# A grid of small convolutions on one core: cell (0,3) of both image halves as one stage of eight TensorE tiles, with (1,0) placed between the halves of (0,2)

## What was changed

(0,3) of both halves becomes one stage, which stands in half 0's place; half 1's stage of (0,3) has no jobs left. It has the same four jobs and PSUM banks as one half had before, but its weights are 64 columns wide instead of 128, and a step has eight matmuls of 32 partitions by 64 columns: half 0 writes partitions 0 to 63 of a bank and half 1 partitions 64 to 127. ScalarE and VectorE read four banks instead of eight. Since images of two banks lie side by side in `cell_out`, a transfer of (0,3) takes two images instead of one: SP and POOL each issue 8 transfers of twice the size instead of 16.

The order is written out (`GRID`): (1,0)0 stands between the halves of (0,2), and (1,0)1 behind (0,2)1. Seven half-cells get packs at written places (`PACK_AT`): a pack with place 0 stands ahead of the first bank of the half-cell named, one with place 1 at its end. (2,3)0's pack moves from behind (3,0)0 to ahead of its first bank, and (2,3)1's to ahead of (3,0)1's. `AFTER` has other places for many splits; among them the set of (1,1) moves from (0,1)1 to (1,0)1, and the L3 set of (0,1) from (2,1)0 to (2,3)1.

```diff
+PACK_AT = {(1, 1, 0): (((0, 3, 0), 0), ((0, 3, 0), 0)), (1, 1, 1): (((0, 3, 0), 1), ((0, 3, 0), 1)),
+           (1, 2, 0): (((1, 1, 0), 1), ((1, 1, 1), 0)), (1, 2, 1): (((1, 1, 1), 1), ((1, 2, 0), 0)),
+           (1, 0, 0): (((0, 1, 1), 1),), (1, 0, 1): (((0, 2, 0), 1),), (2, 3, 1): (((3, 0, 1), 0),)}
+GRID = [(0, 0, 0), (0, 0, 1), (0, 1, 0), (0, 1, 1), (0, 2, 0), (1, 0, 0), (0, 2, 1), (1, 0, 1),
+        (0, 3, 0), (0, 3, 1), (1, 1, 0), (1, 1, 1), (1, 2, 0), (1, 2, 1), (2, 0, 0), (2, 0, 1),
+        (1, 3, 0), (1, 3, 1), (2, 1, 0), (2, 1, 1), (2, 2, 0), (2, 2, 1), (3, 0, 0), (3, 0, 1),
+        (2, 3, 0), (2, 3, 1), (3, 1, 0), (3, 1, 1), (3, 2, 0), (3, 2, 1), (3, 3, 0), (3, 3, 1)]
...
+def joint(s):
+
+    return s[0] != "L1" and s[1:] == (0, ROWS - 1)
...
+    if (c, r) == (0, ROWS - 1):
+        return [(t, 2, 2 * Q * b + Q * item_of(r, stream), t) for t in (0, 2)]
...
-        return [("cell", i, b) for i in range(first, first + N_GRID) for b in range(HALVES)]
+        return [("cell", first + ORDER.index((c, r)), b) for c, r, b in GRID]
...
+    return 0 if joint(SETS[st[1]]) and st[2] == 1 else len(jobs_in(*SETS[st[1]][1:]))
...
+            if (c, r, st[2]) in PACK_AT:
+                for which, (at, place) in zip(("early", "late")[2 - len(PACK_AT[c, r, st[2]]):], PACK_AT[c, r, st[2]]):
+                    o = next(o for o in cells[:n][::-1] if SETS[o[1]][1:] + (o[2],) == at)
+                    packed_at.setdefault((o, place if place <= 0 else len(jobs[o]) + 1), []).append((which, st))
+                continue
...
-            bank_no = len(jobs[at]) + 1 if m == n - 1 else 0 if soon else 1
+            bank_no = len(jobs[at]) + 1 if m == n - 1 else 0 if soon or ((c, r) == (2, 3) and st[2] == 0) else 1
...
+                            for o in above:
+                                if n == 0:
+                                    pe.wait_ge(high_done, high_no[jobs[o][t]])
+                                if plane == 1 and steps[n - 1][1] == 0:
+                                    pe.wait_ge(cell_written, emptied[jobs[o][t]][1])
+                            sources = [cell_rows[o[2]][cell_no[o] % 2] for o in above]
                         first = rows + off - 1
-                        last = pe.matmul(bank[jobs[st][t] % BANKS][:, :],
...
+                        m = 2 * Q if both else 4 * Q
+                        for part, source in enumerate(sources):
+                            last = pe.matmul(bank[jobs[st][t] % BANKS][m * part:m * part + m, :],
+                                             home[i][lanes, block_no * m:block_no * m + m],
+                                             source[lanes, first:first + PAIRS, dx:dx + SIDE],
+                                             start=n == 0, stop=n == len(steps) - 1)
```

More of the change, by code:

```diff
@@ L338, in moves @@
                 tc, tr = target(c, r, s)
-                if tc == COLS or tc == 0 or (queue == "pool") != (s == RIGHT):
+                if not jobs[st] or tc == COLS or tc == 0 or (queue == "pool") != (s == RIGHT) or s in copied(c, r):
                     continue
[L341 to L345, removed]
+                quad = places(tc, tr, s)[0][1]
+                for b in range(HALVES) if joint(SETS[i]) else [h]:
+                    goal = inp[b][tr].rearrange("p i e a x -> p i e (a x)")
+                    for image, each, lane, slot in lanes_of(c, r, s, b):
                         for par in range(2):
@@ L349, in moves @@
                             length = 2 * each * STORED * PITCH - par * PITCH
[L350 to L355, removed]
+                            give, take = (v.rearrange("p i e x -> p (i e x)") for v in
+                                          (source[p:p + C, slot:slot + each], goal[d:d + C, image:image + each]))
+                            found.append(((b, slot + each - 1) if joint(SETS[i]) else (h, slot + each - 1), arrival(b, tr, s), give[:, 0:length],
+                                          take[:, par * PITCH:par * PITCH + length]))
+            return [(move[0][1],) + move[1:] for move in sorted(found, key=lambda move: move[0])]
         def copies(st, engine):
@@ L367, in copies @@
                 quad = places(tc, tr, s)[0][1]
[L368 removed]
+                for t, (image, each, p, slot) in enumerate(lanes_of(c, r, s, b)):
                     if COPIED_BY[t] != engine:
@@ L433, in build @@
                 tc, tr = target(c, r, s)
-                signal = arrival(b, tr, s) if tc < COLS else None
-                n = len([m for m in moves(st) + moves(st, "pool") if m[1] is signal])
-                if n:
+                for signal in [arrival(h, tr, s) for h in range(HALVES)] if tc < COLS else []:
+                    n = len([m for m in moves(st) + moves(st, "pool") if m[1] is signal])
+                    if not n:
+                        continue
                     totals[signal.name] = totals.get(signal.name, 0) + 16 * n
@@ L566, in conv_in_place @@
                 entered = (i, b) in entries
-                above = None if entered else next(o for o in halves[b] if SETS[o[1]] == (SETS[i][0], 0, r - 1))
+                both = joint(SETS[i])
+                above = [next(o for o in halves[h] if SETS[o[1]] == (SETS[i][0], 0, r - 1))
+                         for h in (range(HALVES) if both else [b])] if not entered else []
                 steps = products(IN_PLACE)
@@ L979, in cell @@
                 n = cell_no[st]
+                if not jobs[st]:
+                    for bank_no in range(2):
+                        pack(st, bank_no)
+                    return
                 if n >= 2:
```

48 lines of the change are left out of this document (21 added, 27 removed), and 3 rows, old and new, of the table AFTER.

## The program it belongs to

```
x = x + L0_conv(gn(x))      # a 4 x 4 grid of 3x3 convolutions
x = x + L1_conv(gn(x))      # one 3x3 convolution
x = x + L2_gates(gn(x))
x = x + L3_conv(gn(x))      # the same grid with other weights
```

## Where the time went without the edit

| | |
|---|---|
| Time, median of 3 runs | 431.91 us (430.34 to 432.33) |
| The profiled execution's own time | 435.94 us |
| Its span, first to last instruction | 434.1 us |
| Mean granted TensorE clock | 0.98 of full speed |
| Busy share: PE, DVE, ACT, POOL | 93%, 69%, 46%, 47% |
| Matmuls | 5149, each with a weight load |

### Its profile

One profiled execution on the slowest core, in us unless ns is written; L12 is line 12 of the kernel. 1 busy time (PEld: TensorE's weight loads), 2 busy tenths in 40 slices (PEclk: granted clock), 3 DMA queues, 4 the chain that ended last, 5 costly groups with the idle time before them and its releaser, 6 DMA issues.

```text
span 434.1 us, 12447 instructions
## 1 busy us (share of the span) xinstructions
PE 403.1 (93%) x5149; PEld 202.5 (47%) x5149; DVE 301.6 (69%) x563; ACT 199.4 (46%) x307; POOL 205.2 (47%) x384
## 2 busy tenths in 40 slices
PE   8999998989999897985998899999999999997884
PEld 5444444445554444543444455445444554444442
DVE  5789967537975346679587789968645954539684
ACT  7555533545526336465201455533545325347363
POOL 6277657955647433300000267657965594442300
PEclk9999999999999998999798999999999999998999
DMA  6076587868879665520000066588677797551701
GB/s 230 13 248 139 130 189 200 190 129 191 186 148 172 130 143 95 122 43 2 1 2 2 12 175 144 127 201 194 155 152 153 142 182 138 98 98 39 111 2 50
DMA packets 27304, 52.90 MB, mean 122 GB/s; under 512 B 11632, under 2 KB 13296, under 8 KB 27248
## 3 DMA queue, kind: packets, MB, share of 16 engines
q1 hardware_dynamic: 14416, 30.24, 30.8%
q0 software_dynamic: 12544, 21.14, 23.4%
q10 hardware_dynamic: 288, 0.72, 0.4%
HBM read 12.81 MB, written 0.52 MB: 31 GB/s over the span
## 4 chain that ended last, share of the span: by engine, by line
PE 57%; POOL 14%; DMA 11%; DVE 8%; ACT 5%; issue 3%; SPq 0%; DVEq 0%; ACTq 0%
PE bank L554 38%; PE bank L598 18%; POOL inp L534 11%; DMA inp<-cell_out 10%; POOL shifts L524 3%; ACT act_out L787 2%; DVE cell_out L1006 2%; DVE inp L718 1%; DVE inp L973 1%; DMA raw<-weights_in 1%; ACT cell_out L781 1%; ACT inp L718 1%; DVE inp L725 1%; DVE stat L860 1%; PE bank L617 1%
## 5 line engine op out<-in xcount | busy, mean ns | idle before, releaser
L534 POOL DMA_DIRECT2D inp<-cell_out x320 | 169.0, 536 | 142.1 <-DVE cell_out L1006 139.1
L787 ACT ACTIVATE act_out<-bank,bias 128x512 f32<-128x512 f32 x160 | 105.3, 687 | 101.3 <-PE bank L598 58.0
L554 PE MATMUL bank<-inp,w_heavy 128*32 128x512 f16 (+1 forms) x1536 | 139.8, 384 | 4.9 <-DMA inp<-cell_out 2.5
L1006 DVE TENSOR_TENSOR cell_out<-act_out,cell_out 128x512 f16<-128x512 f32 x156 | 107.8, 695 | 51.0 <-ACT act_out L787 47.0
L554 PE MATMUL bank<-inp,w_light 96*32 96x512 f16 (+2 forms) x1440 | 119.4, 395 | 12.8 <-DVE inp L973 10.3
L554 PEld LDWEIGHTS bank<-inp,w_heavy 128*32 128x32 f16 (+1 forms) x1536 | 65.1, 102 | 71.0 <-issue 13.8
L554 PEld LDWEIGHTS bank<-inp,w_light 96*32 96x32 f16 (+2 forms) x1440 | 59.8, 104 | 70.7 <-issue 19.8
L781 ACT ACTIVATE cell_out<-bank,bias 128x512 f16<-128x512 f32 x56 | 38.9, 694 | 87.0 <-PE bank L554 64.6
L598 PE MATMUL bank<-cell_out,w_first 32*128 32x512 f16 x1296 | 72.1, 378 | 0.0
L524 POOL DMA_DIRECT2D shifts<-inp x48 | 29.6, 623 | 59.0 <-DMA inp<-cell_out 58.8
L1000 DVE CAST cell_out<-act_out 128x512 f16<-128x512 f32 x100 | 42.9, 429 | 14.2 <-ACT act_out L787 13.5
(11 more groups left out here) (53 smaller groups left out, 170.1 us busy)
## 6 DMA issues: line engine op xcount, KB each, us to landing
inp<-cell_out SPq DMA_DIRECT2D x96, 72.2 KB, 3.6
inp<-cell_out SPq DMA_DIRECT2D x96, 71.2 KB, 3.8
raw<-weights_in SPq DMA_DIRECT2D x8, 672.0 KB, 5.0
inp<-cell_out POOLq DMA_DIRECT2D x128, 36.1 KB, 3.0
raw<-weights_in SPq DMA_DIRECT2D x8, 576.0 KB, 5.0
inp<-cell_out POOLq DMA_DIRECT2D x128, 35.1 KB, 3.2
shifts<-inp POOLq DMA_DIRECT2D x16, 144.5 KB, 3.1
inp<-cell_out POOLq DMA_DIRECT2D x32, 72.2 KB, 4.4
```

The lines of the kernel that those rows point to most:

```text
L534: pool.dma_start(to, source).then_inc(signal, 16)
L554: last = pe.matmul(bank[j % BANKS][p:p + m, :], home[i][0:rows, w:w + m], source[:, off:off + PAIRS, dx:dx + SIDE], start=n == 0, stop=n = ...
L787: act.activation(act_out[:, n % T_RING, :], bank[j % BANKS][:, :], ACT.Relu, bias=bias[:, col + part[k]:col + part[k] + 1], scale=1.0 / W_ ...
L1006: dve.tensor_tensor(low, t, high, ALU.subtract).then_inc(cell_written, 1)
```

## Expected

TensorE, busy 93% of the span, was taken to bound the kernel. 435.94 - 11.8 (joint stage) + 1.0 (order) - 2.5 (stalls) - 2.0 (tail) = 420.6, less 4.0 offset 416.6; forecast 416 us, range 407 to 425.

## On the chip

Run time went down by 2.6%.

The changed kernel takes 421.84 us (median of 4 executions, 419.25 to 423.77), the kernel before on the same chip 432.12 (430.34 to 433.99): a ratio of 0.974, interval 0.969 to 0.979. A second measurement, on another chip, gives 423.67 against 433.68, ratio 0.978, interval 0.973 to 0.983. That is 10 us less. Ratios leave out executions over 1.5% above the fastest of their kernel; medians take all.

What follows compares the result with a forecast made beforehand.

Steps and rivals of the forecast that it cites:

- The joint stage: Both halves of (0,3) on TensorE: 6.1 us instead of 12.01, saving 5.9 a grid, 11.8 in all.
- The wait for high parts: At the joint stage, TensorE waits for the high parts of (0,2)1: 0.3 us.
- no packing: Rival at the joint stage: eight tiles save nothing, the stage takes 12.0 us, 428 in all; chance 0.06.
- loads in turn: Rival at the joint stage: eight loads follow each other, the stage takes 21.6 us, 447 in all; chance 0.05.
- The new order: (1,0)0 straight behind (0,2)0: stall 0.2 us there, 1.0 lost over two grids, (1,0)0's DOWN stream sent earlier.
- The stalls: Between (0,3) and (2,3): 3.5 of grid 1's 4.83 us come back, grid 2 loses 1.0, net 2.5 gained.
- transfers swallow the gain: Rival behind the joint stage: later landings take half to all of the 11.8 us; 422 to 428, chance 0.17.
- The charge of 1.0 for denser transfers: In grid 2, which had no stall: 1.0 us lost because transfers are denser in less time.
- The tail: From (2,3)0 on: 4.0 us a grid go, but (3,2)0 waits for UP of (2,3)0; 1.0 a grid kept, 2.0 in all.
- The 1.5 priced for low clock at (2,3): At (2,3), run at 1.2 GHz behind 2.50 us of waiting: 1.5 us a grid, to go with earlier packs.
- The offset: Whole kernel: the runs' median lies 4.03 us below the profiled execution's 435.94, so 4.0 is taken off the sum.
- What was to show it: Joint stage near 6.1 us, 93 to 96 from there to (3,0)0's end, no stall over 0.5 at grid 1's (1,1)0.

Runs made afterwards that it cites:

- before_again: The kernel before, without any edit, profiled a second time; that profiled execution took 431.65 us.
- after_again: The changed kernel, without any edit, timed and profiled a second time; 423.67 us, ratio 0.978 to the kernel before.
- old_order: The changed kernel with (0,2) of both halves before (1,0) again and (1,0)'s packs where the rule puts them; 430.26 us, ratio 0.988 to the kernel before.
- no_joint: The changed kernel with (0,3) in two stages of four tiles again; 430.97 us, ratio 0.992 to the kernel before.
- old_tail: The changed kernel with (2,3)'s packs back behind the first evacuation of (3,0); 425.45 us, ratio 0.983 to the kernel before.
- light_raw: The changed kernel with grid 2's weight loads, from the 20th set on, cut to an eighth of their columns; 421.99 us, ratio 0.969 to the kernel before.
- part_order: The changed kernel with each joint step's matmuls as four of half 0, then four of half 1; 425.09 us, ratio 0.977 to the kernel before.

## Afterwards

### Why the prediction was right, and where it was off

Two profiled executions of each kernel (before and before_again, after and after_again), cut at the same starts of stages, with the difference of their means; the forecast's terms are put where they belong (the tail's -1.0 a grid is -2.5 and -1.5 at (2,3), +2.4 ahead of (3,2)0, +0.6 behind it):

| stretch | before us | after us | difference of means | forecast |
|---|---|---|---|---|
| to the start of (0,3), grid 1 | 54.2, 55.5 | 54.8, 55.0 | +0.1 | +0.2 |
| (0,3), grid 1 | 12.1, 12.1 | 6.7, 6.7 | -5.4 | -5.6 |
| to (3,2)0 | 122.6, 118.5 | 116.8, 116.4 | -3.9 | -5.1 |
| (3,2)0 to (3,3)0 | 10.3, 10.3 | 13.3, 11.9 | +2.3 | +0.6 |
| (3,3)0 to (0,3) of grid 2 | 83.6, 81.7 | 81.0, 83.3 | -0.5 | +0.2 |
| (0,3), grid 2 | 12.1, 12.1 | 6.7, 6.7 | -5.4 | -5.6 |
| to (3,2)0 | 117.0, 117.4 | 116.8, 117.7 | 0.0 | -0.6 |
| (3,2)0 to (3,3)0 | 10.3, 10.3 | 11.9, 13.0 | +2.2 | +0.6 |
| (3,3)0 to the end | 12.0, 12.0 | 12.0, 12.1 | 0.0 | 0 |
| sum | 434.1, 429.8 | 420.1, 422.7 | -10.6 | -15.3 |

The direction, the range and the largest term were right. The sum was 4.7 us too large, and two of its steps account for nearly all of that: the stalls and the tail.

- **The joint stage**, "I take 6.1 us": 6.16 where nothing holds it (old_order). The wait for high parts, "0.3", costs 0.55. The argument from loads that overlap and from the burst behind a stall held, and with it the rivals of no packing (0.06) and of loads in turn (0.05) fall. The Trainium skill's figures ("TensorE: Matmul & The Clock Gate", section "Measured speedup vs the span model") led to an estimate of 7.0; the trace doesn't agree: 27 steps of eight tiles take 6.16 us, 27 of four 6.13, under 1% longer and not 16%.
- **The new order.** (1,0)0 waits 0.16 us in grid 1, forecast 0.2. That it brings (1,0)'s DOWN stream in time for (1,1)0 is shown: without it VectorE's pack and TensorE wait for that stream in both grids, and the stalls of old_order, 6.2 and 4.4 us a grid, are larger than those before.
- **The stalls**, "Net 2.5 gained": this is a step that failed, in size. On the two executions forecast and read, grid 1 gives 3.1 back (4.83 to 1.73; forecast 3.5) and grid 2 loses 2.4 (forecast 1.0), net 0.7. Over two executions of each kernel the stalls are 4.83 and 3.01 before, 4.13 and 3.54 after: nothing gained. In no_joint, with order, packs and splits but without the joint stage, there are none; with the joint stage about 3.8 are back (0.6 to 6.2 in nine executions). That is the rival "transfers swallow the gain" (chance 0.17) at a third of the stage's gain, below the half at which the rival begins (by its own terms it adds up to 424 to 430, not 422 to 428). Its reasons against were weak: the issues saved are 16 a grid by the prediction's own count, not 24, and the share is not the same, since the same transfers in less time raise it from 0.71 to 0.75 in no_joint to 0.87 to 0.89. The charge of 1.0 for denser transfers was the right thought, too small. By which mechanism the stalls come back stays open (light_raw above).
- **The tail**, "I take 1.0 a grid": the chain was right (no idle time at (2,3)0; 2.3 to 3.4 us ahead of (3,2)0, set by UP of (2,3)0, with low clock behind), its size not: low clock cost 1.3 to 2.7 at (3,2), and in two stretches of four another 1.4 or more at (3,3)0, which the forecast didn't have. So this is the second step that failed, in size: of the 2.0 forecast nothing was left (31.5 us from (3,0)1 to (3,3)0 against 31.2 before and 31.7 in old_tail). The 1.5 priced for low clock at (2,3) was itself one draw: in before_again the granted clock behind the same 2.50 us of idle time is 1.00, and (2,3)1 waits 0.62 us instead.
- **The offset**, "the runs' median is 4.03 lower, and I take that as an offset", held. Before's profiled execution was 4 us longer than its median by chance (before_again), and a forecast of the median has to leave that out. On the first two profiled executions alone the difference is 14.0 us, near the forecast's 15.3; that is luck, because it contains those 4 us, which the change didn't save.
- **What was to show it.** (3,0)0 begins 93.8 and 94.2 us behind the joint stage and takes 2.1, so it ends at 95.9 and 96.3, at and just over the upper edge of the 93 to 96 named; a stall of 0.60 at (1,1)0 of grid 1, just over the 0.5. The 2.6 us between the grids by which the first two executions differ were in no step, and aren't the change's: the second two differ the other way, 81.7 and 83.3.

Left open: what a single transfer waits for when the engines are 0.87 busy (light_raw cuts only the weights' bytes), why some executions have no stall at that share, and the 0.60 us "issue" at (1,1)0, which came and went between executions.

### What to carry to other kernels

When a stage on the critical engine is shortened, work out the transfers per us behind it anew: here 5.4 us less raised the DMA share from 0.73 to 0.88, and a third to a half of the stage's gain was lost again behind it, in most executions as stalls. A stall or a piece of low clock read from one execution is a draw; before its removal is priced, a second profile is worth its cost. So is one of the changed kernel before two executions are compared stretch by stretch. An idle time that is only moved keeps its price where low clock follows it; a few matmuls of zeros in it, or the late transfer on a second queue, took back more than the move of the pack.

### What the runs showed of the hardware

- 27 steps of eight matmuls of 32 rows by 64 columns took 6.16 us (old_order), 27 steps of four of 32 by 128 took 6.13 (after); in the other order of the same eight, 7.01 for 213 of the 216 matmuls, in grid 2 (part_order).
- Behind 2.53 us of idle time in old_order, grid 1, (3,2) ran at full clock (8.13 us), behind 2.50 in the changed kernel it took 11.15: the same idle time is followed by no low clock or by much of it.
- Ahead of (2,3)0 the same 2.50 us of idle time was followed by a granted clock of 0.50 in before (393 to 395 us) and of 1.00 in before_again (389.3 to 393.6).
- 30 us behind the joint stage with a DMA share of 0.88 (203 GB/s) had no stall in old_tail, grid 1; 30 us at 0.87 (189 GB/s) held one of 1.62 us at their end in the changed kernel, grid 2.
